# Expert output constants: loaded per tile, or resident and indexed by a register

## The chip, the cores and the metric

One core of a Trainium2 chip runs the whole program. The metric is device microseconds of one execution. Before the change three runs gave a median of 925.88 us, between 925.3 and 927.58. Engines: TensorE (PE; its weight loads are PEld), VectorE (DVE), ScalarE (ACT), GpSimd (POOL), and SyncE (SP), which here only issues DMAs.

## The reference

2048 tokens of 128 features pass three stages, each on the layer-normalized `x` and added to it:

```
x = x + 0.5 * moe(layernorm(x))
x = x + attention(layernorm(x))
x = x + 0.5 * moe(layernorm(x))

def moe(x):                       # 8 experts, the best 2 per token
    p = softmax(x @ Wr + br);  probs, idx = top_k(p, 2);  probs /= probs.sum()
    h = layernorm(relu(x @ W1[e] + b1[e])) * g1[e] + be1[e]      # 128 -> 512
    y = layernorm(relu(h @ W2[e] + b2[e])) * g2[e] + be2[e]      # 512 -> 128
    out = sum over the two experts of gate * y
```

Both expert stages use the same weights.

## The kernel before, in words

`program` (line 1825) runs `ffn_phase` (line 93) as "f0", the attention, and `ffn_phase` as "f1". `X`, the tokens, stays in SBUF throughout. Each phase is a block with one instruction stream per engine, written out by hand; streams meet only at semaphores, and a block ends when all its streams have ended.

An expert phase has these parts. VectorE and ScalarE normalize the tokens; SP stores the normalized rows to `x_rows` in HBM (line 328). TensorE and VectorE route: they pick two experts per token and sort the 4096 picks into NS = 39 tiles of 128 rows, each tile of one expert. `eid` holds the expert of each tile, `gat_u` the rows to gather, `sca_u` where results go; `sources_found` and `routed` say that these are ready. The first phase (`prepares`) also folds g1, be1 and the biases into W1, W2 and a row `c2` of output constants per expert, which goes to HBM as `c2_kept` (line 335) and comes back from there; the second phase loads the kept weights instead (lines 318 to 322 and 330).

Then comes the loop over the 39 tiles, unrolled on every engine and pipelined over some seven steps:

- POOL gathers the rows of tile i with an indirect DMA (line 398) and scatters the result to `y_rows` (line 403). LEAD = 11 gathers go ahead, then scatter i and gather i + 11 alternate.
- TensorE turns the gathered tile (lines 643 and 644), multiplies by W1 (653 to 655), turns h (662), multiplies by W2 (673). It fetches the tile's expert into a register (line 647).
- ScalarE copies out of PSUM, applies ReLU and takes square roots (lines 507 to 529).
- VectorE's step i (lines 861 to 901) does a reciprocal for tile i - 2, `yg` for tile i - 6 (line 871), statistics of y for tile i - 4, `yo` for tile i - 6 (line 881, which the scatter awaits), statistics of h for tile i (line 885), `z` for tile i - 2 (line 890), and joins statistics (897, 899).
- The tile's output constants are three rows of 128 values of its expert: c2 (read at line 890), g2 (871) and be2 (881). SP loads them for each tile into a ring of XG = 8 buffers, each row to all 128 partitions (lines 351 to 357): it waits until the buffer's earlier tile is done (`yo_done`), fetches the expert into a register and issues three DMAs. Line 889 waits for them.

```
for i in range(NS):
    if i >= XG:
        sp.wait_ge(yo_done, i - XG + 1)
    e = sp.value_load(eid[0:1, i:i + 1], min_val=0, max_val=E - 1)
    for part in range(3):
        sp.dma_start(post[:, i % XG, part, :], rows_of[part][bass.ts(e, D)].partition_broadcast(P))...
    if prepares and i == XG - 1:
        keep_weights()
```

In the first phase SP also stores the prepared weights for the second one, behind the constants of the eighth tile (`keep_weights`, lines 340 to 348: wrc, w1un, W1h, W1l and W2, five DMAs).

Behind the loop SP waits until all results are in `y_rows` (line 362) and loads them back in token order as `Yk` (line 366, four DMAs of 512 KB); VectorE, ScalarE and POOL weight and add them to X (lines 915 to 926, 558, 421). SP waits for the kept weights (line 368) before the first phase ends.

Of the kernel before, what the change touches and what calls it, by code (L numbers as in the profile page):

```python
# [10 lines left out]
ALU = mybir.AluOpType  # L11
# [3 lines left out]
P = 128  # L15
D = 128
TOK = 2048
NT = TOK // P
E = 8
# [6 lines left out]
NS = K * TOK // P + E - 1  # L26
XB = 4
XG = 8
# [64 lines left out]
def ffn_phase(nc, tag, c, w, X, scratch, x_in=None, x_out=None):  # L93
# [7 lines left out]
    prepares = x_in is not None  # L101
    ctx = ExitStack()
    with ctx:
        def sb(name, shape, dt=FP32):
            return ctx.enter_context(nc.sbuf_tensor(f"{tag}_{name}", shape, dt))

        def sem(name):
            return nc.alloc_semaphore(name=f"{tag}_{name}")


        W1h = sb("W1h", [P, E * F], FP16)
        W1l = sb("W1l", [P, E * F], FP16)
        w1un = sb("w1un", [P, 1])
        W2 = sb("W2", [P, E * FC, D])
        wrc = sb("wrc", [P, E])
        br = sb("br", [P, E])
        post = sb("post", [P, XG, 3, D])

        stats = sb("stats", [P, NT, 6])
        mv = sb("mv", [P, NT, 2])  # L120
# [41 lines left out]
        eid = sb("eid", [1, NS + XB], I32)  # L162
# [47 lines left out]
        br_loaded = sem("br_loaded")  # L210
        w1_loaded = sem("w1_loaded")
        w2_loaded = sem("w2_loaded")
        post_loaded = [sem(f"post_loaded{n}") for n in range(XG)]
        const = sem("const")
        chain_v = sem("chain_v")
        chain_p = sem("chain_p")
# [82 lines left out]
        @block.sync  # L299
        def _(sp):  # L300
            if prepares:
                src = x_in.rearrange("b (t p) d -> p (b t) d", p=P)
                for half in range(2):
                    sp.dma_start(X[:, halves[half], :], src[:, halves[half], :]).then_inc(x_loaded[half], 16)
                sp.dma_start(wr[:, :], w["Wr"]).then_inc(wr_loaded, 16)
                sp.dma_start(b1[:, :], w["b1"].rearrange("e (q j) -> (e q) j", j=E * F // P)).then_inc(b1_loaded, 16)
                sp.dma_start(gb_rows[0:E * FC, :], w["be1"].rearrange("e (c p) -> (e c) p", p=P)).then_inc(gb_loaded, 16)
                sp.dma_start(gb_rows[E * FC:2 * E * FC, :], w["g1"].rearrange("e (c p) -> (e c) p", p=P)).then_inc(gb_loaded, 16)
                sp.dma_start(W1[:, :].rearrange("p (e f) -> p e f", e=E), w["W1"].rearrange("e d f -> d e f")).then_inc(w1_loaded, 16)
                sp.dma_start(br[:, :], w["br"].partition_broadcast(P)).then_inc(br_loaded, 16)  # L310
                sp.dma_start(W2[:, :, :], w["W2"].rearrange("e (c p) d -> p (e c) d", p=P)).then_inc(w2_loaded, 16)
                sp.dma_start(b2row[:, :], w["b2"].rearrange("e d -> (e d)").unsqueeze(0)).then_inc(b2_loaded, 16)
                sp.wait_ge(parts_done, 1)
                for part in range(3):
                    sp.dma_start(rows[part:part + 1, :].rearrange("o (p j) -> o p j", p=P),
                                 b1part[:, part, :]).then_inc(rows_done, 16)
            else:
                sp.dma_start(wrc[:, :], scratch["wrc"]).then_inc(wr_loaded, 16)
                sp.dma_start(br[:, :], w["br"].partition_broadcast(P)).then_inc(br_loaded, 16)
                sp.dma_start(w1un[:, :], scratch["w1un"]).then_inc(w1_loaded, 16)  # L320
                sp.dma_start(W1h[:, :], scratch["w1h"]).then_inc(w1_loaded, 16)
                sp.dma_start(W1l[:, :], scratch["w1l"]).then_inc(w1_loaded, 16)

            dst = x_rows.rearrange("(t p) d -> p t d", p=P)
            for half in range(2):
                sp.wait_ge(xh_done, half + 1)
                sp.wait_ge(xl_done, half + 1)
                sp.dma_start(dst[:, halves[half], :], xhl[:, halves[half], :, :].rearrange("p t w d -> p t (w d)")).then_inc(x_stored, 16)
            if not prepares:
                sp.dma_start(W2[:, :, :].rearrange("p j d -> p (j d)"), scratch["w2c"]).then_inc(w2_loaded, 16)  # L330
            else:
                sp.wait_ge(mc_done, 2)
                sp.dma_start(scratch["mean"].unsqueeze(0), mc[1:2, :]).then_inc(mean_stored, 16)
                sp.wait_ge(c2row_done, 1)
                sp.dma_start(scratch["c2"].unsqueeze(0), c2row[:, :]).then_inc(c2_stored, 16)
                sp.wait_ge(mean_stored, 16)
                sp.dma_start(meanb[:, :], scratch["mean"].partition_broadcast(P)).then_inc(mean_loaded, 16)
                sp.wait_ge(c2_stored, 16)

            def keep_weights():  # L340
                sp.dma_start(scratch["wrc"], wrc[:, :]).then_inc(kept_stored, 16)
                sp.dma_start(scratch["w1un"], w1un[:, :]).then_inc(kept_stored, 16)
                sp.wait_ge(w1h_done, E)
                sp.dma_start(scratch["w1h"], W1h[:, :]).then_inc(kept_stored, 16)
                sp.wait_ge(w1l_done, E)
                sp.dma_start(scratch["w1l"], W1l[:, :]).then_inc(kept_stored, 16)
                sp.wait_ge(w2c_done, 1)
                sp.dma_start(scratch["w2c"], W2[:, :, :].rearrange("p j d -> p (j d)")).then_inc(kept_stored, 16)

            rows_of = [scratch["c2"], w["g2"].rearrange("e d -> (e d)"), w["be2"].rearrange("e d -> (e d)")]  # L350
            sp.wait_ge(routed, 1)
            for i in range(NS):
                if i >= XG:
                    sp.wait_ge(yo_done, i - XG + 1)
                e = sp.value_load(eid[0:1, i:i + 1], min_val=0, max_val=E - 1)
                for part in range(3):
                    sp.dma_start(post[:, i % XG, part, :], rows_of[part][bass.ts(e, D)].partition_broadcast(P)).then_inc(post_loaded[i % XG], 16)
                if prepares and i == XG - 1:
                    keep_weights()

            for buf in range(XB):
                sp.wait_ge(y_stored[buf], 16 * len(range(buf, NS, XB)))
            for half in range(2):
                for k in range(K):
                    src = y_rows[k * TOK:(k + 1) * TOK, :].rearrange("(t p) d -> p t d", p=P)
                    sp.dma_start(Yk[:, k, halves[half], :], src[:, halves[half], :]).then_inc(yk_loaded[half][k], 16)
            if prepares:
                sp.wait_ge(kept_stored, 80)
            if x_out is not None:
                dst = x_out.rearrange("b (t p) d -> p (b t) d", p=P)  # L370
                for half in range(2):
                    sp.wait_ge(x_new, half + 1)
                    sp.dma_start(dst[:, halves[half], :], X[:, halves[half], :]).then_inc(out_stored, 16)
                sp.wait_ge(out_stored, 32)
# [329 lines left out]
        def _(dve):  # L704
# [154 lines left out]
            def step(i, u):  # L859
# [9 lines left out]
                if live(i - 6):  # L869

                    dve.scalar_tensor_tensor(out=yg[:, par, :], in0=y[:, v, :], scalar=mvp[:, v, 1, 0:1],
                                             in1=post[:, (i - 6) % XG, 1, :], op0=ALU.subtract, op1=ALU.mult).then_inc(scaled, 1)
                if live(i - 4):
                    dve.wait_ge(y_done, i - 3)
                    dve.bn_stats(stat2[:, par, :], y[:, u, :]).then_inc(measured, 1)
                if live(i - 6):
                    if not (static and i - 6 < XB):
                        dve.wait_ge(y_stored[v], 16 // XB * (i - 6 - v))
                    dve.wait_ge(rs_done, i - 1)
                    dve.wait_ge(scaled, i - 5)  # L880
                    dve.scalar_tensor_tensor(out=yo[:, v, :], in0=yg[:, par, :], scalar=rsp[:, v, 1:2],  # L881
                                             in1=post[:, (i - 6) % XG, 2, :], op0=ALU.mult, op1=ALU.add).then_inc(yo_done, 1)
                if live(i):
                    dve.wait_ge(h_done, i + 1)
                    dve.bn_stats(stat1[:, par, :], h[:, par, :]).then_inc(measured, 1)  # L885
                if live(i - 2):
                    dve.wait_ge(y_ps, i - 1)
                    dve.wait_ge(rs_done, i - 1)
                    dve.wait_ge(post_loaded[(i - 2) % XG], 48 * ((i - 2) // XG) + 48)
                    dve.scalar_tensor_tensor(out=z[:, par, :], in0=ps_y[par][:, 0:D], scalar=rsp[:, v, 0:1],  # L890
                                             in1=post[:, (i - 2) % XG, 0, :], op0=ALU.mult, op1=ALU.add).then_inc(z_done, 1)
                if not static or live(i) or live(i - 4):
                    dve.wait_ge(measured, 2 * i - 2 if not static else min(i + 1, NS) + min(max(i - 3, 0), NS))
                    dve.nop(nofuse=True)
# [5 lines left out]
                if aggregated:  # L900
                    aggregated[-1].then_inc(mv_done, 1)

            for i in range(NS + 6):
                step(i, i % XB)

# [983 lines left out]
```

## Time and profile before

| | |
|---|---|
| median of 3 runs | 925.88 us |
| profiled execution | 922.32 us |
| its span, first to last instruction | 920.6 us |
| mean granted TensorE clock | 0.898 |
| PE busy | 713.0 us (77%) |
| VectorE busy | 628.7 us (68%) |
| ScalarE busy | 650.6 us (71%) |
| POOL busy | 569.8 us (62%) |
| DMA packets; of these under 512 B | 120979; 46803 |
| DMA bytes moved | 88.39 MB |

The first expert phase takes up about the first quarter of the span, the second about the last fifth. Busy time leaves out register, semaphore and DMA-issuing instructions. A shorter stretch is read by its own rows: the timeline of one engine gives start and duration of each instruction and, in brackets, the idle time before it with what ended it; the waits sum this by pair. A queue's name ends in q (SPq, DVEq): these are instructions of the engine's sequencer. The time from a DMA's issue to its landing is given as minimum, median and maximum, or as the median alone.

### The profile page before, as it was taken

The page shows a single profiled execution, that of the slowest core. Times are in us where ns is not written, and L with a number is a line of the kernel's source. Part 1 is how long each engine was busy: PE and PEld are TensorE (multiplying, and loading weights), DVE is VectorE, ACT ScalarE, POOL GpSimd, SP SyncE. Part 2 cuts the span into 40 slices and gives each one's busy share as a digit, 9 for nine tenths or more (in the row PEclk, how much of TensorE's full clock was granted, in tenths as well). Part 3 has the DMA queues.
Part 4 walks back from the last instruction along what each step waited for, and adds up shares of the span by engine and source line. Part 5 has one row for each costly group of instructions (what it writes and reads, how often), then busy time and mean ns, then how long its engine had stood idle before and what let it go on. Part 6 is the DMA issues. An engine that isn't in the chain of part 4 may idle for free. (4 is left out here: it accounts for less than half of the span.)

```text
span 920.6 us, 25272 instructions
## 1 busy us (share of the span) xinstructions
PE 713.0 (77%) x7181; PEld 498.1 (54%) x7181; DVE 628.7 (68%) x1947; ACT 650.6 (71%) x1251; POOL 569.8 (62%) x625
## 2 busy tenths in 40 slices
PE   6966588820298999999999999999998526977950
PEld 5444365520264666666666666666665524655740
DVE  6864455635688778788877888888784393654753
ACT  5474366621477999999999999999999414754751
POOL 2254355622321988888998888889889304655632
PEclk9988889975689999999999999999999656988995
DMA  8149768545230344343334434333431247465525
GB/s 267 40 86 209 85 107 104 97 58 137 79 80 9 74 105 86 87 97 79 86 80 103 91 82 101 80 80 80 102 80 36 78 175 69 100 110 95 104 75 148
DMA packets 120979, 88.39 MB, mean 96 GB/s; under 512 B 46803, under 2 KB 102547, under 8 KB 120150
## 3 DMA queue, kind: packets, MB, share of 16 engines
q1 hardware_dynamic: 115926, 77.41, 41.5%
q0 software_dynamic: 4992, 10.23, 3.6%
q8 instruction: 29, 0.48, 0.2%
q14 instruction: 32, 0.26, 0.1%
HBM read 36.84 MB, written 12.46 MB: 54 GB/s over the span
## 5 line engine op out<-in xcount | busy, mean ns | idle before, releaser
L1234 POOL TENSOR_TENSOR at_Pl<-at_Pf,at_Ph 128x512 f16<-128x512 f32 x288 | 332.0, 1160 | 49.2 <-ACT at_Ph L1315 45.9
L1308 ACT ACTIVATE at_Pf<-at_bank,lnscale,at_unscale 128x512 f32<-128x512 f32 x288 | 223.2, 775 | 16.0 <-POOL at_Pl L1234 4.1
L1315 ACT ACTIVATE at_Ph<-at_Pf 128x512 f16<-128x512 f32 x288 | 179.4, 623 | 0.0
L1659 DVE CUSTOM_DVE_ANT_0 at_mx_masked<-at_bank,maskrow 128x128 bf16<-128x128 f32 (+3 forms) x256 | 125.0, 489 | 44.5 <-PE at_bank L1449 40.4
L403 POOL DMA_INDIRECT y_rows<-f_yo,f_sca_u x78 | 76.6, 982 | 120.5 <-DVE f_yo L881 116.3
L1486 PE MATMUL at_bank<-at_V,at_Ph 128*128 (+1 forms) x1152 | 140.5, 193 | 3.2 <-POOL at_Pl L1234 3.2
L398 POOL DMA_INDIRECT f_xg<-x_rows,f_gat_u x78 | 82.6, 1060 | 94.0 <-DVE f_gat_u L823 70.8
L1488 PE MATMUL at_bank<-at_V,at_Ph 128*128 (+1 forms) x1152 | 137.5, 193 | 0.0
L1490 PE MATMUL at_bank<-at_V,at_Pl 128*128 (+1 forms) x1152 | 136.8, 195 | 0.0
L1463 PE MATMUL at_bank<-at_QQ,at_KK 128*128 128x512 f16 (+3 forms) x384 | 126.2, 329 | 8.4 <-ACT at_Pf L1308 7.5
L1486 PEld LDWEIGHTS at_bank<-at_V,at_Ph 128*128 128x128 f16 x1152 | 109.0, 98 | 25.7 <-issue 6.7
L1467 PE MATMUL at_bank<-at_QM,at_KM 128*128 128x512 f16 (+3 forms) x384 | 121.9, 326 | 1.1 <-DVE at_QM L1693 1.1
L1449 PE MATMUL at_bank<-at_KK,at_QQ 128*128 128x512 f16 (+3 forms) x384 | 121.5, 331 | 0.8 <-DVE at_mx L1659 0.6
L1488 PEld LDWEIGHTS at_bank<-at_V,at_Ph 128*128 128x128 f16 x1152 | 107.1, 97 | 13.8
L1490 PEld LDWEIGHTS at_bank<-at_V,at_Pl 128*128 128x128 f16 x1152 | 108.2, 98 | 0.0
L673 PE MATMUL f_bank<-f_W,f_hT 128*128 x624 | 98.1, 305 | 10.7 <-DVE f_z L890 9.0
L885 DVE BATCH_NORM_STATS2 f_stat<-f_h 128x6 f32<-128x512 f32 x78 | 54.1, 693 | 75.1 <-ACT f_h L507 74.8
L673 PEld LDWEIGHTS f_bank<-f_W,f_hT 128*128 128x128 f32 x624 | 83.2, 207 | 22.2 <-issue 20.8
L1663 DVE TENSOR_REDUCE at_mx<-at_bank 128x1 f32<-128x512 f32 x128 | 88.0, 688 | 8.8 <-PE at_bank L1449 7.4
L519 ACT ACTIVATE f_hT<-f_bank 128x512 f32<-128x512 f32 x78 | 46.6, 597 | 65.4 <-PE f_bank L662 65.4
L513 ACT ACTIVATE f_xgT<-f_bank 128x256 f16<-128x256 f32 x78 | 29.4, 377 | 56.2 <-PE f_bank L644 56.1
L507 ACT ACTIVATE f_h<-f_bank,f_w1un 128x512 f32<-128x512 f32 x78 | 53.6, 687 | 11.9 <-PE f_bank L655 8.4
(271 smaller groups left out, 1589.6 us busy)
## 6 DMA issues: line engine op xcount, KB each, us to landing
at_KK<-at_KH SPq DMA_DIRECT2D x64, 128.0 KB, 2.4
f_post<-c_kept SPq DMA_DIRECT2D x78, 64.0 KB, 7.3
f_post<-in_L_ffn_g_dram SPq DMA_DIRECT2D x78, 64.0 KB, 8.7
f_post<-in_L_ffn_be_dram SPq DMA_DIRECT2D x78, 64.0 KB, 11.4
f_Yk<-y_rows SPq DMA_DIRECT2D x8, 512.0 KB, 6.1
at_QQ<-at_QH SPq DMA_DIRECT2D x32, 128.0 KB, 2.3
at_QQ<-at_QL SPq DMA_DIRECT2D x32, 128.0 KB, 2.4
at_QM<-at_QH SPq DMA_DIRECT2D x32, 128.0 KB, 2.3
```

The lines of the kernel that those rows point to most:

```text
L673: last = pe.matmul(ps_y[par][:, 0:D], hT[:, par, ch * P:(ch + 1) * P], w2[:, bass.ds(e * (FC * D) + ch * D, D)], start=(ch == 0), stop=(ch ...
L1234: pool.tensor_tensor(Pl[:, (NC * s + t) % RP, :], Pf[:, t % RF, :], Ph[:, (NC * s + t) % RP, :], ALU.subtract).then_inc(pl_done, 1)
L1308: act.activation(Pf[:, t % RF, :], ps_st[(s + t) % RS][:, :], ACT.Exp, bias=c["lnscale"][:, 0:1], scale=unscale[:, 0:1]).then_inc(exp_done, 1)
L1315: act.activation(Ph[:, (NC * s + t) % RP, :], Pf[:, t % RF, :], ACT.Copy).then_inc(ph_done, 1)
L1449: pe.matmul(ps_mx[t % 2][:, 0:cols], QQ[g][s][:, i * P:(i + 1) * P], KK[g][s][:, k0:k0 + cols], start=True, stop=True).then_inc(mx_ps, 1)
L1463: pe.matmul(out, KK[g][s][:, j * P:(j + 1) * P], QQ[g][s][:, q0:q0 + cols], start=True, stop=False, skip_group_check=True)
L1467: last = pe.matmul(out, KM[s][:, j * P:(j + 1) * P], QM[s][:, q0:q0 + cols], start=False, stop=not diag, skip_group_check=True)
L1486: pe.matmul(out, Ph[:, r, b:b + P], V[:, bass.ds(at + HS, HS + 1)], start=(Q, j) in OPENS and i == q0 // P, stop=False, skip_group_check=True)
L1488: pe.matmul(out[:, 0:HS], Ph[:, r, b:b + P], V[:, bass.ds(at, HS)], start=False, stop=False, skip_group_check=True)
L1490: last = pe.matmul(out, Pl[:, r, b:b + P], V[:, bass.ds(at + HS, HS + 1)], start=False, stop=t + 1 == DONE_AT[Q], skip_group_check=True)
L1659: dve.tensor_tensor_reduce(out=mx_masked[:, t % 2, 0:cols], in0=ps_mx[t % 2][:, 0:cols], in1=c["maskrow"][:, 512 - cols:512], scale=1.0, s ...
L1663: dve.tensor_reduce(mx[:, k0 // 512, i:i + 1], ps_mx[t % 2][:, 0:cols], AX.X, ALU.max).then_inc(mx_done, 1)
```

## The change

`post` becomes `[P, 3, E * D]` and holds c2, g2 and be2 of all eight experts; its size is the same. SP loads it with three transfers of 512 KB a phase, and the loop of loads with its waits and register loads is gone, as is SP's wait for `routed`. VectorE fetches the tile's expert into a register in the step of `z`, keeps it in a list, and indexes the constants with it at the three places that read them. It waits for the constants once. The prepared weights are stored behind the loading of `Yk`; there the five DMAs of before are issued, three of which (W1h, W1l, W2) are of 1 or 2 MB.

```diff
@@ -114,7 +114,7 @@
         W2 = sb("W2", [P, E * FC, D])
         wrc = sb("wrc", [P, E])
         br = sb("br", [P, E])
-        post = sb("post", [P, XG, 3, D])
+        post = sb("post", [P, 3, E * D])
 
         stats = sb("stats", [P, NT, 6])
         mv = sb("mv", [P, NT, 2])
@@ -210,7 +210,7 @@
         br_loaded = sem("br_loaded")
         w1_loaded = sem("w1_loaded")
         w2_loaded = sem("w2_loaded")
-        post_loaded = [sem(f"post_loaded{n}") for n in range(XG)]
+        post_loaded = sem("post_loaded")
         const = sem("const")
         chain_v = sem("chain_v")
         chain_p = sem("chain_p")
@@ -321,6 +321,10 @@
                 sp.dma_start(W1h[:, :], scratch["w1h"]).then_inc(w1_loaded, 16)
                 sp.dma_start(W1l[:, :], scratch["w1l"]).then_inc(w1_loaded, 16)
 
+            if not prepares:
+                sp.dma_start(post[:, 0, :], scratch["c2"].partition_broadcast(P)).then_inc(post_loaded, 16)
+            sp.dma_start(post[:, 1, :], w["g2"].rearrange("e d -> (e d)").partition_broadcast(P)).then_inc(post_loaded, 16)
+            sp.dma_start(post[:, 2, :], w["be2"].rearrange("e d -> (e d)").partition_broadcast(P)).then_inc(post_loaded, 16)
             dst = x_rows.rearrange("(t p) d -> p t d", p=P)
             for half in range(2):
                 sp.wait_ge(xh_done, half + 1)
@@ -337,26 +341,8 @@
                 sp.dma_start(meanb[:, :], scratch["mean"].partition_broadcast(P)).then_inc(mean_loaded, 16)
                 sp.wait_ge(c2_stored, 16)
 
-            def keep_weights():
-                sp.dma_start(scratch["wrc"], wrc[:, :]).then_inc(kept_stored, 16)
-                sp.dma_start(scratch["w1un"], w1un[:, :]).then_inc(kept_stored, 16)
-                sp.wait_ge(w1h_done, E)
-                sp.dma_start(scratch["w1h"], W1h[:, :]).then_inc(kept_stored, 16)
-                sp.wait_ge(w1l_done, E)
-                sp.dma_start(scratch["w1l"], W1l[:, :]).then_inc(kept_stored, 16)
-                sp.wait_ge(w2c_done, 1)
-                sp.dma_start(scratch["w2c"], W2[:, :, :].rearrange("p j d -> p (j d)")).then_inc(kept_stored, 16)
-
-            rows_of = [scratch["c2"], w["g2"].rearrange("e d -> (e d)"), w["be2"].rearrange("e d -> (e d)")]
-            sp.wait_ge(routed, 1)
-            for i in range(NS):
-                if i >= XG:
-                    sp.wait_ge(yo_done, i - XG + 1)
-                e = sp.value_load(eid[0:1, i:i + 1], min_val=0, max_val=E - 1)
-                for part in range(3):
-                    sp.dma_start(post[:, i % XG, part, :], rows_of[part][bass.ts(e, D)].partition_broadcast(P)).then_inc(post_loaded[i % XG], 16)
-                if prepares and i == XG - 1:
-                    keep_weights()
+            if prepares:
+                sp.dma_start(post[:, 0, :], scratch["c2"].partition_broadcast(P)).then_inc(post_loaded, 16)
 
             for buf in range(XB):
                 sp.wait_ge(y_stored[buf], 16 * len(range(buf, NS, XB)))
@@ -365,6 +351,14 @@
                     src = y_rows[k * TOK:(k + 1) * TOK, :].rearrange("(t p) d -> p t d", p=P)
                     sp.dma_start(Yk[:, k, halves[half], :], src[:, halves[half], :]).then_inc(yk_loaded[half][k], 16)
             if prepares:
+                sp.wait_ge(w1h_done, E)
+                sp.wait_ge(w1l_done, E)
+                sp.wait_ge(w2c_done, 1)
+                sp.dma_start(scratch["wrc"], wrc[:, :]).then_inc(kept_stored, 16)
+                sp.dma_start(scratch["w1un"], w1un[:, :]).then_inc(kept_stored, 16)
+                sp.dma_start(scratch["w1h"], W1h[:, :]).then_inc(kept_stored, 16)
+                sp.dma_start(scratch["w1l"], W1l[:, :]).then_inc(kept_stored, 16)
+                sp.dma_start(scratch["w2c"], W2[:, :, :].rearrange("p j d -> p (j d)")).then_inc(kept_stored, 16)
                 sp.wait_ge(kept_stored, 80)
             if x_out is not None:
                 dst = x_out.rearrange("b (t p) d -> p (b t) d", p=P)
@@ -869,7 +863,7 @@
                 if live(i - 6):
 
                     dve.scalar_tensor_tensor(out=yg[:, par, :], in0=y[:, v, :], scalar=mvp[:, v, 1, 0:1],
-                                             in1=post[:, (i - 6) % XG, 1, :], op0=ALU.subtract, op1=ALU.mult).then_inc(scaled, 1)
+                                             in1=post[:, 1, bass.ts(experts[0], D)], op0=ALU.subtract, op1=ALU.mult).then_inc(scaled, 1)
                 if live(i - 4):
                     dve.wait_ge(y_done, i - 3)
                     dve.bn_stats(stat2[:, par, :], y[:, u, :]).then_inc(measured, 1)
@@ -879,16 +873,18 @@
                     dve.wait_ge(rs_done, i - 1)
                     dve.wait_ge(scaled, i - 5)
                     dve.scalar_tensor_tensor(out=yo[:, v, :], in0=yg[:, par, :], scalar=rsp[:, v, 1:2],
-                                             in1=post[:, (i - 6) % XG, 2, :], op0=ALU.mult, op1=ALU.add).then_inc(yo_done, 1)
+                                             in1=post[:, 2, bass.ts(experts.pop(0), D)], op0=ALU.mult, op1=ALU.add).then_inc(yo_done, 1)
                 if live(i):
                     dve.wait_ge(h_done, i + 1)
                     dve.bn_stats(stat1[:, par, :], h[:, par, :]).then_inc(measured, 1)
                 if live(i - 2):
                     dve.wait_ge(y_ps, i - 1)
                     dve.wait_ge(rs_done, i - 1)
-                    dve.wait_ge(post_loaded[(i - 2) % XG], 48 * ((i - 2) // XG) + 48)
+                    experts.append(dve.value_load(eid[0:1, i - 2:i - 1], min_val=0, max_val=E - 1))
+                    if i - 2 == 0:
+                        dve.wait_ge(post_loaded, 48)
                     dve.scalar_tensor_tensor(out=z[:, par, :], in0=ps_y[par][:, 0:D], scalar=rsp[:, v, 0:1],
-                                             in1=post[:, (i - 2) % XG, 0, :], op0=ALU.mult, op1=ALU.add).then_inc(z_done, 1)
+                                             in1=post[:, 0, bass.ts(experts[-1], D)], op0=ALU.mult, op1=ALU.add).then_inc(z_done, 1)
                 if not static or live(i) or live(i - 4):
                     dve.wait_ge(measured, 2 * i - 2 if not static else min(i + 1, NS) + min(max(i - 3, 0), NS))
                     dve.nop(nofuse=True)
@@ -900,6 +896,7 @@
                 if aggregated:
                     aggregated[-1].then_inc(mv_done, 1)
 
+            experts = []
             for i in range(NS + 6):
                 step(i, i % XB)
```

## Rows read from the trace of the kernel before

**Rows 1.** Timeline of TensorE, line 643: start, us, what [idle before <- releaser].

```profile
52.53 0.29 PE L643 MATMUL f_bank<-identh,f_xg 128*128 128x128 f16 x1 [6.65 <-DVE f_W1l L838]
...
186.76 0.28 PE L643 MATMUL f_bank<-identh,f_xg 128*128 128x128 f16 x1 [4.32 <-DMA f_xg<-x_rows,f_gat_u]
...
765.06 0.26 PE L643 MATMUL f_bank<-identh,f_xg 128*128 128x128 f16 x1 [5.18 <-DMA f_xg<-x_rows,f_gat_u]
...
774.89 0.22 PE L643 MATMUL f_bank<-identh,f_xg 128*128 128x128 f16 x1
...
818.91 0.22 PE L643 MATMUL f_bank<-identh,f_xg 128*128 128x128 f16 x1
...
834.54 0.22 PE L643 MATMUL f_bank<-identh,f_xg 128*128 128x128 f16 x1
...
884.59 0.22 PE L643 MATMUL f_bank<-identh,f_xg 128*128 128x128 f16 x1
```

**Rows 2.** A stretch: PE, PEld, DVE, ACT, POOL busy; PEclk, DMA share, GB/s.

```profile
818.00:831.00 13.00, 12.64 (x86) 9.12 (x85) 8.27 (x34) 9.69 (x25) 8.54 (x9) 0.99 0.52 101
```

**Rows 3.** Waits, whole span: us in total, times, longest us.

```profile
PE f_bank L643 <- DMA f_xg<-x_rows,f_gat_u: 41.6, 20, 6.0
...
DVE f_z L890 <- DMA f_post<-in_L_ffn_be_dram: 45.4, 24, 8.9
```

**Rows 4.** DMA, us to landing: two issues; line 398 (the gathers); meanb (512 KB).

```profile
f_post<-in_L_ffn_be_dram SPq DMA_DIRECT2D x78, 64.0 KB, 11.4
...
w2c_kept<-f_W SPq DMA_DIRECT2D x1, 2048.0 KB, 26.1
...
DMA to landing us min/median/max: 2.7/9.2/17.7
...
DMA to landing us min/median/max: 3.6/3.6/3.6
```

**Rows 5.** Timeline of SP and POOL: lines 328, 398 and 403.

```profile
19.12 1.15 SPq L328 DMA_DIRECT2D x_rows<-f_xhl  x2
...
40.05 1.19 POOL L398 DMA_INDIRECT f_xg<-x_rows,f_gat_u  x1 [31.81 <-DVE f_gat_u L823]
...
70.93 1.00 POOL L403 DMA_INDIRECT y_rows<-f_yo,f_sca_u  x1 [10.24 <-DVE f_yo L881]
...
828.57 0.97 POOL L398 DMA_INDIRECT f_xg<-x_rows,f_gat_u  x1 [0.30 <-issue]
```

**Rows 6.** Timeline of VectorE: line 885 in two steps in a row.

```profile
827.65 0.69 DVE L885 BATCH_NORM_STATS2 f_stat<-f_h 128x6 f32<-128x512 f32 x1 [0.66 <-ACT f_h L507]
...
830.26 0.70 DVE L885 BATCH_NORM_STATS2 f_stat<-f_h 128x6 f32<-128x512 f32 x1 [0.72 <-ACT f_h L507]
```

**Rows 7.** Waits of line 890 (188:206; 887:903), then the timeline of 205:224.

```profile
DVE f_z L890 <- DMA f_post<-in_L_ffn_be_dram: 3.2, 2, 1.7
...
DVE f_z L890 <- DMA f_post<-in_L_ffn_be_dram: 3.4, 2, 2.3
...
205.48 3.73 SPq L366 DMA_DIRECT2D f_Yk<-y_rows  x4
...
215.02 1.90 POOL L421 TENSOR_TENSOR f_Yk<-f_Yk,f_gate 128x1024 f32<-128x1024 f32 x1 [10.94 <-DMA f_Yk<-y_rows]
...
218.03 1.23 DVE L926 TENSOR_TENSOR X<-X,f_Yk 128x1024 f32<-128x1024 f32 x1
```

**Rows 8.** Register instructions, ns min/median/max; then two issues in SP's timeline.

```profile
L355 SPq TENSOR_LOAD <-f_eid x78: 262/268/1064, 43.1 to 882.4; - x78
...
L1679 DVEq FUSED_REGOPS  x28: 64/100/132, 339.4 to 689.0; - x28
...
45.05 0.38 SPq L357 DMA_DIRECT2D f_post<-in_L_ffn_be_dram  x1
...
46.21 0.34 SPq L357 DMA_DIRECT2D f_post<-c_kept  x1
```

**Rows 9.** DMA, 66 to 106 us in 40 slices of 1 us: GB/s.

```profile
GB/s 76 78 102 92 45 283 166 38 2 10 31 38 68 63 285 426 156 45 115 422 471 365 467 406 447 349 330 237 126 70 34 50 64 56 42 60 44 73 41 64
```

## The prediction

> **What bounds the kernel now.** The program is an expert phase, the attention, and a second expert phase. The diff touches the expert phases alone, so I read those two, first by the spacing of one instruction that occurs once a tile. TensorE turns the gathered tokens of each of 39 tiles at line 643. In the first phase these turns run from 52.53 to 186.76 us, in the second from 765.06 to 884.59 us [rows 1]: 134.2 and 119.5 us for 38 steps, 3.53 and 3.15 us a step. In a stretch without stalls six steps take 834.54 - 818.91 = 15.63 us, 2.6 us a step [rows 1], and there TensorE is busy 12.64 of 13 us at a granted clock of 0.99, its upper level [rows 2]. So an undisturbed phase is TensorE's, at 2.6 us a tile, and about 50 us of the two phases are stalls.
>
> The waits say whose. TensorE stood 41.6 us before line 643 until a gather had landed, and VectorE 45.4 us before line 890 until the tile's constants (`post`) had landed [rows 3]. Both are DMAs. A gather lands in 2.7 us at best, 9.2 in the median, 17.7 at worst, and one constant load of only 64 KB takes 11.4 us [rows 4]. What a gather may take follows from POOL's order: gather i+11 is issued behind scatter i. Scatter 0 starts at 70.93 us [rows 5], 18.4 us after the first turn; with the scatter's and the gather's own issue (1.00 + 0.30 + 0.97 + 0.30 = 2.57 us for the pair [rows 5]) the gather is under way 20.7 us after turn i, and its tile is turned 11 x 2.6 = 28.6 us after turn i. So a landing up to about 7.9 us is hidden and the median one of 9.2 is not. POOL itself needs 2.57 us a tile, just under TensorE; VectorE idles 0.66 to 0.72 us of each step of 2.61 [rows 5, 6].
>
> **The change part by part.**
>
> *The constant loads.* 117 loads a phase go, with 39 register loads and the waits for `yo_done` on SP, and the wait at line 889 for each tile. VectorE's 45.4 us of waiting end with them. The gathers lose the only steady company they have, and I take their landing to go towards the 2.7 us of rows 4, under the 7.9. Then the first phase's turns take 38 x 2.6 = 98.8 us, and 0.5, an estimate, for the first steps: 99.3 in place of 134.2, 34.9 us saved. In the second the first three steps take 9.8 us (765.06 to 774.89 [rows 1]) and are kept so; 35 x 2.6 = 91.0 follow: 100.8 in place of 119.5, 18.7 saved. Behind the last turn line 890 waits twice more for constants in either phase, 3.2 and 3.4 us together [rows 7], on the way to the last output tile: 6.6 saved. Sum: 34.9 + 18.7 + 6.6 = 60.2 us. Bounds: nothing of the gather part (rival 1), or all of it at 2.57, POOL's own pace (2 us more).
>
> *The resident loads.* Three transfers of 512 KB a phase. The same form, 512 KB of one row to all partitions, landed in 3.6 us [rows 4]. In the first phase g2 and be2 go out ahead of the normalized rows, which SP issues at 19.12 us and the first gather at 40.05 awaits [rows 5]; twice 3.6 us of these 21 is no matter. c2 goes out where the first constant load stands now and so far ahead of the first line 890. In the second phase 1.5 MB stand ahead of the normalized rows and W2 on SP's queue; three times 3.6 us bounds the delay, and between them and the first gather lie the router's some fifty steps on VectorE. Taken at nothing; at most 3 us if W2 is late.
>
> *The register on VectorE.* Per tile one load of the expert's number and up to three address computations. SP has such loads: 268 ns recorded, and 46.21 - 45.43 = 0.78 us from the end of one DMA's issue to the next with a load between [rows 8]. VectorE's address computations in the attention take 100 ns, 132 at most [rows 8]. Serial that is 0.78 + 3 x 0.13 = 1.17 us a tile; VectorE works 2.61 - 0.69 = 1.92, so 3.09, which is 0.49 above TensorE's 2.6 and 38 us over 78 tiles. At the other end it is nothing: the load stands behind the 0.69 us statistics of h [rows 6], and while the engine still awaits or measures h its sequencer may already be at the load. I take it nearer to nothing, because 0.69 us of idle time and 0.69 us of running statistics surround it: nothing in the steady part, and 1 us at the end of each phase, where steps follow each other by latency: 2 us. The tile's product is awaited by ScalarE a step later, so nothing else moves.
>
> The Trainium skill speaks against this part: DMA: Bandwidth & Descriptors, section Latency and other measured facts, puts the floor of a tensor load near 600 ns. The 268 ns recorded are under that, the 0.78 us gap above it; at 600 ns with nothing hidden the estimate would be (1.92 + 0.60 + 0.39 - 2.6) x 78 = 24 us given back.
>
> *The kept weights.* wrc, w1un, W1h, W1l and W2 (4.2 MB) leave the middle of the first phase. There they raised the transfers to 350 to 470 GB/s over 9 us, with the last one landing 26.1 us after its issue [rows 4, 9]; the stalls this caused are in the 34.9 already. They are stored behind the loading of Yk, and SP waits for them before the phase can end. Yk is issued at 205.48 and its last part is used at 215.02; VectorE ends the phase at 218.03 + 1.23 = 219.26 us [rows 7]. Behind 215.0, 4.2 MB at 430 GB/s (the middle of those 9 us) take 9.8, the small transfers and the last receipt some 2: 226.8, or 7.6 us past the old end. Bounds: at 470 GB/s it is about 5; from an issue near 211 with the old 26.1 us it is 18. I take 8, since nothing competes there. The cover is the final sum, 4.2 us, and it is counted. Of the attention nothing moves.
>
> **Sum.** 60.2 - 2 - 8 = 50.2; 2.2 off for steps that run over 2.6: 48 us. The profiled execution took 922.32 us (span 920.6), the median is 925.88: 874.3 in its terms, 877.9 against the median. I forecast 878 us; its own range is 867 to 890 (pace 2.57, stores at 5, no steps over it; or stores at 18).
>
> **The rivals.**
>
> 1. *Gathers stay late.* Their landing could come from reading 128 scattered rows beside the scatters. Then only the middle of the first phase, the tails and VectorE's own waits gain. Against it: the best landing of 2.7 us reads the same kind of rows, and the six undisturbed steps hold gathers and scatters too [rows 1, 4]. For it: the second phase, in which no weights are stored, loses some 20 us too [rows 1]. If the waits outside the stretch of the stores stay, which I put at two thirds of the 41.6 us, 28 fewer are saved: 906 us. The Trainium skill (DMA: Bandwidth & Descriptors, Queues, rings and completion order) has each DMA engine take turns between the queues packet by packet, by which constant loads on SP's queue should hardly delay a gather on POOL's. So far the trace speaks against a harmless company: landings of 9.2 and 17.7 us beside 2.7 [rows 4]. Chance 0.11.
>
> 2. *VectorE becomes the bound.* Wholly serial, as worked out, 38 of the 48 us go: 916 us; half hidden, from 1.92 + 0.68 on it just begins to count. 0.49 us a tile is the most that the rows give without a drained pipeline. Chance of 5 to 38 us: 0.10.
>
> 3. *Slower.* The register instructions drain VectorE: each of the four (one load, three computations) waits for the work before it to end and holds what follows. To the 3.09 us comes the overlap lost at each, about 0.1 us, and the receipt of each preceding result, together some 0.4: 3.5 us a tile, 0.9 x 78 = 70 us against 48 gained: 948 us. It decides from 3.22 us a tile on, where 0.62 x 78 eats the 48 us. Against it: TensorE takes the same load of the expert's number in every step, at line 647, and is busy 12.64 of 13 us all the same [rows 2]. Chance 0.06.
>
> 4. *It doesn't do what it says:* the loads go but their time was idle time under another bound. Against it stand 2.6 us a step wherever no DMA is late. Chance 0.03, 925 us.
>
> **How the numbers follow.** The forecast has 0.70. With rivals 1 and 2 faster runs have 0.91, of which 0.01 goes to no change: 0.90. About 0.3% (2.8 us) is what a measurement here can tell from none; within it 0.04, slower 0.06. The range holds the forecast, with its bounds, and most of rivals 1 and 2: 864 to 908 us.
>
> **What would show it.** Right: turns at line 643 about 2.6 us apart throughout, no wait of line 890 for a DMA, gathers landing under 5 us, the last turn near 152 us in the first phase; SP waiting for the kept weights some 8 us past the final sum. Wrong: gathers still landing near 9 us (rival 1); VectorE idle under 0.1 us a tile, steps at 3 us, and TensorE or POOL waiting for VectorE (2, 3); turns closer but the phase ends unmoved; the store past 237 us.

## The result and the profile after

| | before | after |
|---|---|---|
| median of 4 runs | 925.59 us | 871.54 us (870.05 to 873.93) |
| ratio, 95% interval | | 0.942 (0.9388 to 0.9453) |
| profiled execution; span | 922.32; 920.6 us | 871.71; 869.9 us |
| DMA packets | 120979 | 88145 |

The rows of [rows 1] answer to these of the changed kernel, TensorE's turn of the gathered tile, first and last of each phase (now line 637):

```profile
53.37 0.29 PE L637 MATMUL f_bank<-identh,f_xg 128*128 128x128 f16 x1 [7.37 <-DVE f_W1l L832]
...
151.38 0.22 PE L637 MATMUL f_bank<-identh,f_xg 128*128 128x128 f16 x1
...
737.29 0.27 PE L637 MATMUL f_bank<-identh,f_xg 128*128 128x128 f16 x1 [6.69 <-DMA f_xg<-x_rows,f_gat_u]
...
836.01 0.22 PE L637 MATMUL f_bank<-identh,f_xg 128*128 128x128 f16 x1
```

38 steps take 98.0 and 98.7 us, 2.58 and 2.60 us a step, where they took 134.2 and 119.5. (In a second profile of the changed kernel, the first of the experiments, it is 102.4 and 97.7 us; the first loop's 4 us more lie in its first 20 us, see the account of the bound below.) The waits of [rows 3] and the gathers' landing of [rows 4] (line 398, now 392) have become:

```profile
PE f_bank L637 <- DMA f_xg<-x_rows,f_gat_u: 6.7, 1, 6.7
```

```profile
DMA to landing us min/median/max: 2.4/2.7/7.5
```

The one wait left is for the first gather of the second phase. No wait of line 886, the former 890, for a DMA is left. The stretch that answers to [rows 2]:

```profile
118.00:131.00 13.00, 12.73 (x87) 9.24 (x86) 10.28 (x41) 9.75 (x26) 9.95 (x11) 1.00 0.21 55
```

TensorE is busy 12.73 of 13 us at a granted clock of 1.00, as in the best stretch before; the DMA engines are busy 0.21 of it in place of 0.52. That clock holds from 73 us to the end of the first loop, where it was lower before, in the stretch of the stalls. The same 60 us of the first loop, before and after:

```profile
73.00:133.00 60.00, 40.03 (x235) 29.82 (x234) 25.73 (x106) 27.59 (x70) 26.47 (x28) 0.83 0.78 135
```

```profile
73.00:133.00 60.00, 59.02 (x397) 42.86 (x396) 47.91 (x189) 44.82 (x116) 45.79 (x47) 1.00 0.19 52
```

TensorE was busy 40.03 of 60 us at a mean granted clock of 0.83, so for a part of them at the lower of its two levels (1.2 and 2.4 GHz); it is now busy 59.02 at 1.00. So the first loop got back time at the upper level as well as the waits; how much each is worth was not separated. Where the register is felt on VectorE (the statistics of h, then `z`, then the statistics of the next tile):

```profile
121.36 0.69 DVE L879 BATCH_NORM_STATS2 f_stat<-f_h 128x6 f32<-128x512 f32 x1 [0.48 <-ACT f_h L501]
122.16 0.35 DVE L886 SCALAR_TENSOR_TENSOR f_z<-f_bank,f_rsp,f_post 128x128 f32<-128x128 f32 x1
...
123.90 0.69 DVE L879 BATCH_NORM_STATS2 f_stat<-f_h 128x6 f32<-128x512 f32 x1 [0.35 <-ACT f_h L501]
```

Before the change `z` stood here, behind the statistics at 827.65 us of [rows 6]:

```profile
828.26 0.33 DVE L890 SCALAR_TENSOR_TENSOR f_z<-f_bank,f_rsp,f_post 128x128 f32<-128x128 f32 x1
```

`z` starts 0.80 us behind the statistics in place of 0.61, and the idle time is 0.35 to 0.48 us instead of the 0.66 to 0.72 of [rows 6].

The end of the first phase answers to the last three of [rows 7]:

```profile
167.22 4.04 SPq L352 DMA_DIRECT2D f_Yk<-y_rows  x4
171.37 1.67 SPq L357 DMA_DIRECT2D wrc_kept<-f_wrc  x1
...
176.85 1.89 POOL L415 TENSOR_TENSOR f_Yk<-f_Yk,f_gate 128x1024 f32<-128x1024 f32 x1 [11.03 <-DMA f_Yk<-y_rows]
...
179.86 1.22 DVE L923 TENSOR_TENSOR X<-X,f_Yk 128x1024 f32<-128x1024 f32 x1
194.92 0.33 SPq L1135 DMA_DIRECT2D at_wd<-in_L_attn_w_kv_down_dram  x1
```

The attention's first DMA before the change, and what SP waited for after it:

```profile
224.70 0.35 SPq L1138 DMA_DIRECT2D at_wd<-in_L_attn_w_kv_down_dram  x1
```

```profile
SPq L103 <- DMA w2c_kept<-f_W: 17.8, 1, 17.8
```

From Yk's issue to the attention's first DMA 27.7 us pass; before it was 224.70 - 205.48 = 19.2. The final sum is done at 181.08 us and 13.8 us go by before the attention begins; before, 5.4 us went by there (219.26 to 224.70), with no store to wait for. The difference is the wait for the stores of the prepared weights.

**Where the 50.7 us of the span went,** in this pair of profiles: first loop 36.2 saved, second loop 20.8; from the last turn to Yk 18.72 to 15.84 and 17.88 to 15.77, together 5.0 saved; the stores at the end 8.5 lost; the first turn comes 0.8 us later in the first phase, and 1.5 us later behind the start of the second; the attention took 0.5 more. (Yk of the second phase is issued at 902.47 us before and 851.78 after.) 36.2 + 20.8 + 5.0 - 8.5 - 0.8 - 1.5 - 0.5 = 50.7.

### The profile page after: what moved, and what is told of

Same layout as the page of the kernel before. It is cut to its first block and busy times, and to the rows that moved or that the text cites. A ratio compares the mean times of both kernels' runs of the same rounds, so it can differ in the third digit from the quotient of the medians.

```text
span 869.9 us, 24964 instructions
## 1 busy us (share of the span) xinstructions
PE 696.5 (80%) x7181; PEld 486.9 (56%) x7181; DVE 639.5 (74%) x1947; ACT 648.8 (75%) x1251; POOL 570.2 (66%) x625
## 2 busy tenths in 40 slices
DMA packets 88145, 76.17 MB, mean 88 GB/s; under 512 B 43155, under 2 KB 68947, under 8 KB 87318
## 5 line engine op out<-in xcount | busy, mean ns | idle before, releaser
L667 PE MATMUL f_bank<-f_W,f_hT 128*128 x624 | 90.6, 288 | 2.7 <-ACT f_hT L513 1.5
L667 PEld LDWEIGHTS f_bank<-f_W,f_hT 128*128 128x128 f32 x624 | 76.2, 192 | 16.3 <-issue 16.3
L501 ACT ACTIVATE f_h<-f_bank,f_w1un 128x512 f32<-128x512 f32 x78 | 53.6, 687 | 8.0 <-PE f_bank L649 4.3
L1446 PEld LDWEIGHTS at_bank<-at_KK,at_QQ 128*128 128x128 f16 x384 | 35.6, 98 | 40.6 <-DVE at_mx L1660 13.9
```

The costliest lines, as they stand in the source:

```text
L667: last = pe.matmul(ps_y[par][:, 0:D], hT[:, par, ch * P:(ch + 1) * P], w2[:, bass.ds(e * (FC * D) + ch * D, D)], start=(ch == 0), stop=(ch ...
L1446: pe.matmul(ps_mx[t % 2][:, 0:cols], QQ[g][s][:, i * P:(i + 1) * P], KK[g][s][:, k0:k0 + cols], start=True, stop=True).then_inc(mx_ps, 1)
```

## The experiments

The theory: the per-tile loads of constants made the gathers late, and late gathers stopped TensorE; the stores cost at the end what they had cost in the middle. The rivals: the wait at line 890, the stores, or the sheer number of packets.

Beside the experiments the kernel before took 913 to 915 us, not 925.6. So the changed kernel was run again beside them:

> The changed kernel once more, on the chip of the runs beside it, as their measure. The earlier runs had the kernel before at 925.6 and at 915.0 us on two chips. Theory (what the change saves is the stalls of the loop on that chip, and the rest does not differ): the changed kernel is within 3 us of 871 us on any chip. Rival (everything scales with the chip): its ratio to the kernel before is 0.942 again.

Measured: 870.78 us beside 914.93, ratio 0.9493 (0.9462 to 0.9525). The theory holds as far as it can be seen: the changed kernel is the same on both chips, the kernel before is not. That the length of the stalls is what varies is inferred from this; there is no trace of the kernel before at 915 us. Experiments are compared with 870.8 below; for those on other chips this takes the changed kernel to be the same there too.

**The stores alone.** The kernel before, with `keep_weights()` behind the loading of Yk:

```diff
-                if prepares and i == XG - 1:
-                    keep_weights()
...
             if prepares:
+                keep_weights()
                 sp.wait_ge(kept_stored, 80)
```

> The kernel before with one part of the change alone: the five stores of the prepared weights go out behind the loading of Yk, the constants are still loaded per tile. Theory (late gathers come mainly from the constant loads): the first phase's loop gains the stalls that the stores made, about 15 us (its turns took 134.2 us, the second phase's 119.5 without stores), and its end loses the 8.5 us that the changed kernel shows there: 918 to 922 us, gathers still landing near 9 us. Rival (the stores in the middle were the larger cause): 895 us or less.

Measured: 912.89 beside 915.0, ratio 0.9985 (0.9963 to 1.0007): no change that can be told. Gathers still land at 10.1 us in the median, and Yk to attention takes 26.6 us. In its trace the first loop takes 117.8 us (134.2 in that of the kernel before) and the second, which nothing changed, 114.2 (119.5). Since that one is shorter too, how much of the first loop's 16 us is the stores' can't be told; the end loses 7.4 (26.6 against 19.2). The 6.5 us (15 less 8.5) that the theory left over, counted from 925.6, are not seen in the total. The rival falls: by itself the stores' move carries none of the gain.

**The loads without a waiter.** The changed kernel, with the old loop of SP beside the resident constants, into a buffer nobody reads:

```diff
+            for i in range(NS):
+                if i >= XG:
+                    sp.wait_ge(yo_done, i - XG + 1)
+                    sp.wait_ge(idle_loaded[i % XG], 48 * (i // XG))
+                e = sp.value_load(eid[0:1, i:i + 1], min_val=0, max_val=E - 1)
+                for part in range(3):
+                    sp.dma_start(idle[:, i % XG, part, :], rows_of[part][bass.ts(e, D)].partition_broadcast(P))...
...
```

> The changed kernel with the old per-tile loads of c2, g2 and be2 beside the resident ones, paced as before, into a buffer that nobody reads; line 890's wait for constants stays gone. Theory (the loads delay the gathers, whoever waits for them): gathers land at 8 to 10 us in the median, TensorE waits 25 us or more for them, 890 to 905 us. Rival (the loss was line 890's wait): gathers may land later, but under the 7.9 us that are hidden, 871 to 876 us.

Measured: 912.41 us, ratio to the kernel before 0.9956 (0.9927 to 0.9986). Of the 44 us that the change gains there, all but 2.5 are gone, more than the 890 to 905 us of the theory, though no engine but SP, which paces them, waits for these loads. TensorE's wait for gathers, and their landing:

```profile
PE f_bank L651 <- DMA f_xg<-x_rows,f_gat_u: 34.8, 19, 6.4
```

```profile
DMA to landing us min/median/max: 6.0/8.9/11.0
```

This is the decisive run. Its two loops take 123.2 and 112.7 us, 35.8 more than those of the changed kernel beside it (102.4 and 97.7), and TensorE waits 29.7 us more for gathers (34.8 against 5.1). Taking VectorE's wait away (45.4 us in [rows 3]) brings 2.5 us as long as the gathers are late; nearly all of the cost came with the late gathers.

**The same number of packets, from different rows.** As the last kernel, with another source (the fp16 buffer has rows of the same 512 bytes, and SP first waits until the normalized rows are stored):

```diff
-                    sp.dma_start(idle[:, i % XG, part, :], rows_of[part][bass.ts(e, D)].partition_broadcast(P))...
+                    sp.dma_start(idle[:, i % XG, part, :], rows_of[part][bass.ts(e, P), :])...      # x_rows
```

> As the kernel with loads that nobody waits for, but each load reads 128 different rows of 512 bytes (of the normalized tokens) where that one reads one row 128 times: the same count, size and issue. Theory (128 reads of the one row are what is slow, 11.4 us for 64 KB): these loads land in 3 to 4 us, gathers stay under 5, 871 to 875 us. Rival (the number of packets is what delays a gather): gathers at 8 to 10 us, 890 to 905 us.

Measured: 873.84 us, ratio 0.9518 (0.948 to 0.9556); no turn waits for a gather but the first of the second phase. The two kernels move the same number of packets (121847 and 121849); how fast these loads and the gathers beside them land, the trace of the second doesn't give. The two kernels in the same stretch, first the one row, then the different rows (columns as in [rows 2]):

```profile
100.00:140.00 40.00, 31.31 (x188) 22.37 (x187) 22.30 (x84) 21.43 (x55) 21.76 (x23) 0.89 0.60 107
```

```profile
100.00:140.00 40.00, 39.26 (x265) 28.55 (x264) 31.99 (x126) 29.70 (x79) 30.60 (x31) 1.00 0.46 128
```

The second moves more (128 GB/s against 107) in less DMA time (0.46 against 0.60), with TensorE busy 39.3 of 40 us. So it is not the number of packets: what differs is that each load reads one row of 512 bytes 128 times.

**One load of the three**, c2 or be2:

```diff
-                for part in range(3):
+                for part in range(1):          # c2;  range(2, 3) for be2
...
```

> As the kernel with per-tile loads that nobody waits for, with one of the three loads, the row of c2. Theory (128 reads of one row each delay the gathers in proportion): gathers land at 4 to 6 us, under the 7.9 that are hidden, so the time stays near the changed kernel's: 871 to 880 us. Rival (any such load in the queues is enough): gathers at 8 us or later, 890 us or more.

> As the kernel with a third of the per-tile loads, but the one load left reads the row of be2, an input, in place of the row of c2, which the kernel itself wrote. Theory (three such loads behind each other are what piles up): be2 alone lands in under 4 us, gathers under 3.5, 868 to 875 us. Rival (the two input tensors are the slow ones, wherever they lie): be2 lands at 6 us or more and gathers at 5 or more, 875 to 895 us.

Measured: 870.1 and 871.91 us, ratios 0.9517 (0.9473 to 0.956) and 0.9562 (0.9529 to 0.9595), both at the changed kernel's time. The loads and the gathers of the two kernels:

```profile
f_idle<-c_kept SPq DMA_DIRECT2D x78, 64.0 KB, 2.8
f_xg<-x_rows,f_gat_u POOLq DMA_INDIRECT x78, 2.8
```

```profile
f_idle<-in_L_ffn_be_dram SPq DMA_DIRECT2D x78, 64.0 KB, 3.0
f_xg<-x_rows,f_gat_u POOLq DMA_INDIRECT x78, 2.9
```

A single one-row load for each tile lands in 3 us and delays no turn, whether it reads c2 or be2; so the delay is not in proportion, by which the gathers would have landed at 4 to 6 us. Three behind each other land in 7.3 to 11.4 us in the kernel before. The loss comes with three for each tile. Whether it is that they stand directly behind each other or that there are three in 2.6 us was not tried: no run spaced them out.

**The stores at the start of the loop.** The changed kernel, with the block of five stores moved up:

```diff
             if prepares:
                 sp.dma_start(post[:, 0, :], scratch["c2"].partition_broadcast(P)).then_inc(post_loaded, 16)
+                sp.wait_ge(w1h_done, E)
+                sp.wait_ge(w1l_done, E)
+                sp.wait_ge(w2c_done, 1)
+                sp.dma_start(scratch["wrc"], wrc[:, :]).then_inc(kept_stored, 16)
...
+                sp.dma_start(scratch["w2c"], W2[:, :, :].rearrange("p j d -> p (j d)")).then_inc(kept_stored, 16)
```

> The changed kernel with its five stores issued as soon as the prepared weights are ready, at about 55 us, with resident constants. Theory (without the constant loads a gather may land 4 us late unseen, and the first eleven are issued by 61 us and needed until 80): the stores are hidden, the first phase ends without the wait for them, 8.5 us less: 862 to 865 us. Rival (the stores hold up the gathers in any case, as in the kernel before): the loop loses 10 to 15 us and the end gains 8.5: 873 to 878 us.

> The changed kernel with the five stores issued when the prepared weights are ready, beside the unmodified changed kernel on one chip. Theory (the stores are hidden there, the end of the first phase loses only the wait for them): 7 to 9 us under the changed kernel. Rival (part of the earlier difference was the chip): 0 to 4 us under it.

Measured: 863.94 us (ratio 0.9444, 0.9401 to 0.9487) and, beside the changed kernel, 865.78 (0.946, 0.9417 to 0.9503). SP's queue in the first of the two:

```profile
55.88 0.32 SPq L349 DMA_DIRECT2D wrc_kept<-f_wrc  x1
...
58.88 0.98 SPq L353 DMA_DIRECT2D w2c_kept<-f_W  x1
168.01 3.86 SPq L360 DMA_DIRECT2D f_Yk<-y_rows  x4
187.31 0.34 SPq L1135 DMA_DIRECT2D at_wd<-in_L_attn_w_kv_down_dram  x1
```

Yk to attention is 19.3 us again, 7.7 to 8.4 less than in the two profiles of the changed kernel, and the first loop runs at 2.60 us a step (2.66 in the second of the two kernels). By the medians side by side it is 5.0 us, under the 7 to 9 expected, and the two ratios' intervals overlap. The place of the gain is shown, its exact size is not. By the medians it is the fastest version here. With the constants resident the stores do no harm in the loop that can be seen: its first loops of 98.8 and 101.2 us lie within the 98.0 to 102.4 of the changed kernel's two profiles.

**The small stores alone.** wrc and w1un, rows of 32 and 4 bytes, go out behind c2; the rest stays:

```diff
                 sp.dma_start(post[:, 0, :], scratch["c2"].partition_broadcast(P)).then_inc(post_loaded, 16)
+                sp.dma_start(scratch["wrc"], wrc[:, :]).then_inc(kept_stored, 16)
+                sp.dma_start(scratch["w1un"], w1un[:, :]).then_inc(kept_stored, 16)
...
-                sp.dma_start(scratch["wrc"], wrc[:, :]).then_inc(kept_stored, 16)
-                sp.dma_start(scratch["w1un"], w1un[:, :]).then_inc(kept_stored, 16)
```

> The changed kernel with only wrc and w1un (rows of 32 and of 4 bytes) stored early, at about 44 us; W1h, W1l and W2 stay behind Yk. In the changed kernel's trace some 6 us of the end pass at 10 to 75 GB/s with the DMA engines busy, between Yk and the large stores. Theory (the small rows cause that): 5 to 6 us less, 865.5 to 867 us. Rival (the large stores start slowly by themselves): no change, 871 to 872 us.

Measured: 867.19 us, ratio 0.9469 (0.9443 to 0.9495), 3.6 under the changed kernel where 5 to 6 were expected; Yk to attention 21.3 us against 27.7 and 27.0. What moved from 165 to 200 us, in 40 slices, in the changed kernel and in this one:

```profile
GB/s 75 75 0 30 140 335 332 290 290 290 290 290 367 403 75 28 9 37 19 28 0 28 318 440 431 496 403 449 374 524 374 112 0 0 0 84 201 215 295 375
```

```profile
GB/s 75 75 0 75 75 0 43 124 341 330 290 290 291 290 290 390 421 440 412 440 515 440 412 412 431 468 112 19 0 0 2 157 211 220 323 421 400 360 288 90
```

Eight slices of 0.875 us with 0 to 75 GB/s between Yk and the large stores are gone. 4.5 KB in tiny rows held up the end by some 6 us (27.7 and 27.0 against 21.3); that the whole time shows 3.6 of them is within what the first loop varies by.

**The register on VectorE.** Taken away (output constants of expert i modulo 8, so other values), then loaded twice and three times:

```diff
-                    experts.append(dve.value_load(eid[0:1, i - 2:i - 1], min_val=0, max_val=E - 1))
+                    experts.append((i - 2) % E)
```

```diff
+                    for again in range(1):         # range(2)
+                        dve.value_load(eid[0:1, i - 2:i - 1], min_val=0, max_val=E - 1)
```

> The changed kernel without VectorE's register load: the output constants of tile i are those of expert i modulo 8, so the values are not those of the reference. Theory (the register work stands beside VectorE's idle time and is seen at the two ends only): 1 to 2 us less, 869.5 to 871. Rival (it paces the loop): a step falls under 2.57 us, 10 us or more less, 862 or under.

> The changed kernel with the expert's number loaded twice per tile on VectorE; the first copy is not used. Theory (the first load runs beside the 0.61 us in which the statistics of h occupy the engine and pushes the next instruction from 0.61 to 0.80 us behind their start; a further one, 0.30 + 0.19 + 0.02 us, is wholly seen): VectorE's idle time of 0.37 us a step is used up and the step goes from 2.57 to about 2.75 us, 14 us more with 3 at the ends: 885 to 891 us. Rival (VectorE's sequencer runs ahead of the engine, so such loads are free): 874 us or less.

> As the kernel with one more register load, with two more. Theory: VectorE paces the loop outright, 2.57 - 0.37 + 1.1 = 3.3 us a step, 57 us more in two loops and 6 at the ends: 925 to 940 us, slower than the kernel before. Rival (ahead of the engine): 880 us or less.

Measured: 870.56, 880.26 and 925.3 us; ratios 0.95 (0.947 to 0.953), 0.9634 (0.9585 to 0.9683) and 1.0087 (1.0051 to 1.0123). Without the register the total can't be told from the changed kernel's 870.8; in the trace only the end is shorter, 14.60 us in both phases from the last turn to Yk in place of 15.84 and 15.77. The load in the changed kernel, and the waits of `z` with one and with two more:

```profile
L883 DVEq TENSOR_LOAD <-f_eid x78: 298/304/554, 61.7 to 843.2; - x78
L883 DVEq FUSED_REGOPS  x78: 190/190/212, 62.3 to 843.6; - x78
L883 DVEq SEQ_ASSERT  x78: 23/23/39, 62.6 to 843.8; - x78
```

```profile
DVE f_z L888 <- issue: 49.7, 74, 1.2
```

```profile
DVE f_z L888 <- issue: 95.5, 77, 1.8
...
PE f_bank L667 <- DVE f_z L888: 46.7, 72, 1.9
```

"issue" is VectorE waiting for its own sequencer: 0.67 and 1.24 us a time. Steps take 2.65 and 2.68 us with one more load, 3.19 and 3.12 with two, so that the last load costs some 0.5 us a step (0.54 and 0.44). The end of each phase grows too: from the last turn to Yk it takes 17.8 us with one more load and 20.9 with two, in place of 15.8. The rival (loads run ahead for free) falls; the theory's 14 us with 3 at the ends were 9.5, of which 4 at the ends, since the step came to some 2.66 us and not to 2.75.

## Why the prediction was right, point by point

- **The bound.** 2.6 us a step with TensorE at its upper clock level: measured 2.58 and 2.60. The loops gave 36.2 and 20.8 us, forecast 34.9 and 18.7; the 2.2 us taken off for long steps were not needed in this pair of profiles. In the other profile of the changed kernel the first loop gave 31.8 us (102.4) and the second 21.8, together the 53.6 of the forecast before the 2.2 came off. Those 4 us lie at the start of the first loop: from 53 to 73 us the granted clock was 0.87 and TensorE busy 18.07 us in the first profile, 0.68 and 15.35 in the other; from 73 us on it is 1.00 in both. The forecast has no term for that, so its hit on the loops is good to some 4 us only.
- **Late gathers as the cause, with 7.9 us of landing hidden.** Median landing fell from 9.2 to 2.7 us and the waits went. Kernels with medians of 8.9 and 10.1 us have the stalls, those with 2.6 to 2.9 have none, on either side of the line worked out from POOL's order. No run has a median between 2.9 and 8.9, so the line itself is not tested.
- **The tails.** 6.6 saved less 2 for the register: measured 5.0 net, with 1.2 a phase lost to the register.
- **The register.** "Nearer to nothing" was right, and so was the ground given: idle time and running statistics cover it. Its serial price, put at 1.17 us a tile, was 0.69 (0.30 + 0.19 + 0.02 and 0.06 at each of the three places). It was closer than it looked. Half of the idle 0.69 us is used; one load more and VectorE paces the loop, two more and the kernel is slower than before. Rival 3's turning point was met there. Beside the experiments the change gained 44 us (914.9 - 870.8), which is 0.57 us for each of 78 tiles; with 3.12 to 3.19 us a step, 0.54 to 0.61 over 2.58, the time is 0.9% above the kernel before. The forecast had 0.62 for a gain of 48. The floor near 600 ns that the Trainium skill gives for a tensor load (DMA: Bandwidth & Descriptors, Latency and other measured facts) is not borne out here: 0.30 us recorded, some 0.5 us a load with its register work by the steps of the runs with more loads.
- **The kept weights.** 8 us forecast, 8.5 measured: here the number is in part luck. The forecast had the stores land 7.6 us past the final sum. The last one, issued at 174.50 us, landed 19.0 us later at 193.5, 12.4 past it: the large stores ran at about the 430 GB/s assumed (423 on average over the nine slices from 318 to the second 374, in the first of the rows under "The small stores alone"), but the small ones, put at 2 us with the receipt, held the queue for some 6. What made up for it is time that the forecast didn't count as cover. In the kernel before, 5.4 us lie between the final sum and the attention in any case; now the attention follows 1.4 us behind the last landing, and 12.4 + 1.4 - 5.4 = 8.4 us lost. What fills those 5.4 us stays open. The forecast's low bound of about 5 us also leaves out its own 2 us for the small stores.
- **The resident loads**, taken at nothing: the first turns come 2.3 us later in this pair of profiles, but the other traces give none of it to these loads. With the per-tile loads and no resident ones, in the kernel with the stores moved, the first turn of the first phase stands at 53.30 us (53.37 in the changed kernel). From the second phase's first DMA to its first turn 34.6 us pass in the kernel before, 36.1 in the changed kernel's first profile and 34.6 again in its second. So the zero holds, though the loads took 4.8 to 9.5 us to land and not the 3.6 taken from [rows 4].
- **Rival 1** fell: gathers land early beside scatters (2.7 us in the median), and beside 234 loads of different rows no turn waits for one but the first. The rule named there (the Trainium skill, DMA: Bandwidth & Descriptors, Queues, rings and completion order) fits the run with different rows, where the loads' company is harmless; with 128 reads of one row, three loads deep, taking turns did not protect the gathers.
- **The size.** The profile came to 871.71 us, forecast 874.3. The other 3.6 us of the 878 were added because the profiled run of before was that far under its median; that of after was on its median.

## What to carry to other kernels

Before costing a DMA by the wait for it, look at what else is in flight beside it: here VectorE's own wait for the constants (45.4 us) was worth 2.5 us while the gathers stayed late, and what the same loads did to gathers on another queue was worth nearly all of the 44. Small loads that broadcast one row to all partitions, several for each tile, are worth making resident if they fit. And a store that must land before a phase can end belongs early, where nothing waits for it (here some 8 us by the traces, 5.0 by the medians), above all the tiny ones, which held up the large ones by some 6 us.

## What the runs showed that had not been expected

- Three loads for each tile, each of one 512-byte row to 128 partitions, land in 7 to 11 us and hold back gathers on another queue to 9; one such load lands in 3, and three loads of 128 different rows make no turn wait at a higher rate (128 against 107 GB/s). By what mechanism (the memory that holds the row, or the engines), and whether three spaced apart would do the same, was not tried.
- 4.5 KB of 32- and 4-byte rows, stored to HBM ahead of 4 MB, hold the transfers at 0 to 75 GB/s for about 6 us.
- The kernel before took 10 us less beside the experiments than in the first comparison, the changed one the same within 1 us. That the length of the stalls varied is inferred; why was not tried.
- The stalls went together with a lower granted clock of TensorE (0.83 from 73 to 133 us, 1.00 after the change). With the loads that nobody waits for, the two loops lost 35.8 us, 6.1 more than TensorE's waits for gathers.
